# Gated cross-attention and ternary feed-forward: V becomes the stationary operand, its store moves to ScalarE, results are transposed back later

**Trace summary.** How to read it: one execution, slowest core, us unless ns; L and a number is a source line. 1 busy time by engine, 2 the same in 40 slices (tenths; PEclk the granted TensorE clock), 3 DMA queues, 4 the chain that set the end, 5 groups by cost and what they waited for, 6 DMA issues and landing times. The chain is left out here.

```text
span 403.9 us, 16818 instructions
## 1 busy us (share of the span) xinstructions
PE 366.2 (91%) x6616; PEld 314.0 (78%) x6616; DVE 288.2 (71%) x876; ACT 217.0 (54%) x357; POOL 254.6 (63%) x353
## 2 busy tenths in 40 slices
PE   1866999999999999999999999478699999999996
PEld 1755888888888888888888888356489898989886
DVE  8956798897897898898898887625255656465553
ACT  1424665565566566566557557213665757575750
POOL 7627365865855855855856824340879878786554
PEclk9969999999999999999999999958789999999996
DMA  5633333232332332342242012000000101010112
GB/s 151 151 91 76 81 86 80 71 95 60 82 92 52 84 97 52 80 102 52 78 104 53 17 43 56 2 2 2 2 1 28 54 26 52 26 52 28 52 32 73
DMA packets 56501, 24.40 MB, mean 60 GB/s; under 512 B 28752, under 2 KB 54288, under 8 KB 56464
## 3 DMA queue, kind: packets, MB, share of 16 engines
q1 hardware_dynamic: 55408, 23.48, 23.0%
q10 hardware_dynamic: 1056, 0.39, 0.4%
HBM read 11.27 MB, written 4.19 MB: 38 GB/s over the span
## 5 line engine op out<-in xcount | busy, mean ns | idle before, releaser
L476 ACT ACTIVATE prob<-ps_q,exp_sb 128x512 f32<-128x512 f32 x128 | 92.5, 773 | 94.2 <-PE ps_q L919 84.8
L662 DVE TENSOR_REDUCE nmax<-ps_s 128x8 f32<-128x512 f32 x128 | 82.3, 685 | 10.7 <-PE ps_s L893 7.7
L931 PE MATMUL ps_o<-v_b,prob 128*64 128x54 f32 x2048 | 73.8, 226 | 0.6 <-ACT prob L476 0.6
L931 PEld LDWEIGHTS ps_o<-v_b,prob 128*64 128x64 f32 x2048 | 65.6, 139 | 10.5 <-issue 3.3
L348 POOL TENSOR_TENSOR X<-X,attn 128x256 f32 (+1 forms) x32 | 23.4, 732 | 64.5 <-DVE attn L686 64.2
L1071 PE MATMUL ps_o<-wdT,h 128*128 128x128 f32 x496 | 61.1, 282 | 1.0 <-DVE ctx_in L829 0.9
L1071 PEld LDWEIGHTS ps_o<-wdT,h 128*128 128x128 f32 x496 | 58.2, 196 | 1.6 <-issue 1.0
L893 PE MATMUL ps_s<-km,qm 128*128 128x256 f32 x256 | 51.7, 321 | 5.0 <-issue 3.2
L893 PEld LDWEIGHTS ps_s<-km,qm 128*128 128x128 f32 x256 | 36.5, 192 | 19.3 <-DVE v_b L653 7.9
L914 PE MATMUL ps_q<-qm,km 32*64 32x256 f32 x1024 | 44.2, 402 | 5.3 <-DVE xl L733 1.6
L829 DVE SCALAR_TENSOR_TENSOR ctx_in<-ps_o,rs,X 128x128 f32<-128x128 f32 x62 | 17.5, 344 | 32.5 <-POOL rs L424 32.5
(11 more groups left out here) (132 smaller groups left out, 712.0 us busy)
## 6 DMA issues: line engine op xcount, KB each, us to landing
X<-in_x SPq DMA_DIRECT2D x16, 256.0 KB, 2.8
ctx_in<-in_ctx SPq DMA_DIRECT2D x16, 256.0 KB, 3.2
qm<-q SPq DMA_DIRECT2D x64, 64.0 KB, 2.0
km<-k SPq DMA_DIRECT2D x62, 64.0 KB, 2.0
out<-ctx_in SPq DMA_DIRECT2D x15, 256.0 KB, 2.3
mask_rep<-in_mask_BxS_ik SPq DMA_DIRECT2D x32, 64.0 KB, 3.0
wu_in<-in_L_ffn_w_up SPq DMA_DIRECT2D x1, 256.0 KB, 5.3
wd_in<-in_L_ffn_w_down SPq DMA_DIRECT2D x1, 256.0 KB, 6.2
```

The source lines that it names most:

```text
L476: act.activation(prob[:, b].rearrange("p n s -> p (n s)"), ps_q[:, 512 * b:512 * b + 512], ACT.Exp, scale=cols[:, 0:1], bias=cols[:, 1:2]) ...
L662: dve.tensor_reduce(nmax[:, :, :, a], ps_s[:, 512 * (a % 2):512 * (a % 2) + 512].rearrange("p (h b s) -> p h b s", h=2, b=UB), AX.X, ALU.m ...
L931: last = pe.matmul(ps_o[64 * b:64 * b + 64, 512 * pair + 64 * n:512 * pair + 64 * n + VW], prob[:, pair * 2 + b, n, :], v_b[parity][:, at: ...
```

**Starting point.**

| what | value |
|---|---|
| median of 3 runs | 405.8 us (405.63 to 406.14) |
| profiled execution | 405.69 us, span 403.9 us |
| mean granted TensorE clock | 0.958 of full |
| TensorE busy | 366.2 us, 91% |
| VectorE busy | 288.2 us, 71% |
| GpSimd busy | 254.6 us, 63% |
| ScalarE busy | 217.0 us, 54% |
| weighted values (line 931), 2048 products | 73.8 us of TensorE |
| exponentials (line 476), 128 | 92.5 us of ScalarE |

**Computes.**

```
q = layernorm(x) @ Wq.T + bq ; k = ctx @ Wk.T + bk ; v = ctx @ Wv.T + bv   # 16 heads of 8
score = q . k per head, + (-1e10 where mask == 0)
x = x + tanh(g_xattn) * softmax(score) @ v
# feed-forward, RMS-normalised inputs, ternary weights:
x = x + tanh(g_ffn) * ternary(gelu(ternary(layernorm(x), w_up)), w_down)
ternary(x, w) = (x / (rms(x) + 1e-8)) @ (sign(w) * (|w| > 0.5 * mean|w|)).T
```

**Modification.** Five things are changed at once. V (18 columns for a pair of heads: 8 and a column of ones for each) is the stationary operand and prob moves, so the result comes out transposed, four pairs of heads side by side in 32-row strips of ps_o, rows unused by the products cleared once. ScalarE copies this bank into oT_sb between the second and third exponential of the next unit; TensorE transposes it back two units on, between key scores, and VectorE divides then. ScalarE stores V into v_b without a bias, the ones are written once, and GpSimd adds the gated bias of V to X. VectorE adds the bias of k from the third group on. The start and the end are reordered: products whose result isn't used (keep_busy), statistics and norms of the feed-forward stage at other places, the denominators' last steps on VectorE, and the last group's banks and sums of squares moved.

```diff
+def bias_values(g):
+    if isinstance(g, int) and g == 0:
+        pool.wait_ge(s_bvrow, 1)
+    pool.tensor_tensor(X[:, bass.ds(g * GP, GP), :], X[:, bass.ds(g * GP, GP), :],
+                       bv_row[:, :].unsqueeze(1).to_broadcast([P, GP, P]), ALU.add).then_inc(s_xb, 1)
...
 # GpSimd, step of a group
-    residual(g * 2 - 1, 1)
+    residual(g * 2 - 4, 0, g - 2)
+    residual(g * 2 - 3, 1, g - 2)
     layer_norm(g + 3, 1 - parity); mix_keys(g + 3, 1 - parity); key_columns(g + 1, 1 - parity)
-    residual(g * 2, 0)
-    ffn_scalars(g - 1, 1 - parity)
+    bias_values(g + 3)
     # g == GROUPS - 2: ffn_norm(0, 0), ffn_norm(1, 1)
-    # g == GROUPS - 1: ffn_norm(2, 0), ffn_norm(3, 1)
+    # g == GROUPS - 1: ffn_norm(3, 1)
+    ffn_scalars(g - 3, 1 - parity)
+    # g == GROUPS - 2: ffn_norm(2, 0)
...
+def spread_v(g, parity, half):      # ScalarE; was VectorE's, with the bias
+    act.wait_ge(s_v_ps, g * 2 + half + 1)
+    need(act, s_pv_ps, g * 4 - 8 + half * 2 + 2)
+    for c in range(2):
+        rows = slice(64 * c, 64 * c + 64)
+        last = act.copy(v_b[parity][rows, at:at + UB * HP * 2 * VC].rearrange("p (m c e) -> p m c e", c=2, e=VC)[:, :, c, 0:D],
+                        bank[rows, 0:UB * HP * D].rearrange("p (m d) -> p m d", d=D))
+    last.then_inc(s_vb, 1)
+
+def copy_values(u):
+    act.wait_ge(s_pv_ps, u * UP + UP)
+    need(act, s_o_ps, u)
+    act.copy(oT_sb[:, :], ps_o[:, 0:TOK]).then_inc(s_oT, 1)
...
 # exponentials
     for b in range(UB):
+        if b == 2 and not (isinstance(u, int) and u == 0):
+            copy_values(u - 1)
...
+def bias_k(g, parity):              # VectorE, groups 2 on; was ScalarE's
+    dve.wait_ge(s_k_ps, g + 1)
+    dve.wait_ge(d_km[1 - parity], loaded(g - 1, 1 - parity, 64))
+    dve.tensor_tensor(k32[:, :, :, :].rearrange("p u a s -> p a u s"),
+                      ps_m[:, TOK:2 * TOK].rearrange("p (a u s) -> p a u s", a=HQ, u=UP),
+                      b_c[:, 1, :].unsqueeze(2).unsqueeze(3).to_broadcast([P, HQ, UP, 64]), ALU.add).then_inc(s_k32, 1)
...
+def keep_busy(count):
+    for _ in range(count):
+        pe.matmul(ps_o[:, 0:P], ident[:, :], ident[:, :], start=True, stop=True)
...
-def weighted_values(g, parity, unit, pair):
-    for n in range(HP):
-        for b in range(2):
-            last = pe.matmul(ps_o[64 * b:64 * b + 64, 512 * pair + 64 * n:512 * pair + 64 * n + VW],
-                             prob[:, pair * 2 + b, n, :], v_b[parity][:, at:at + VW], start=True, stop=True)
+def weighted_values(g, parity, unit, batches):
+    for b in batches:
+        for n in range(HP):
+            at, row, col = ((unit * UB + b) * HP + n) * 2 * VC, VP * (n % 4), TOK // 2 * (b // 2) + P * (n // 4) + S * (b % 2)
+            last = pe.matmul(ps_o[row:row + 2 * VC, col:col + S], v_b[parity][:, at:at + 2 * VC], prob[:, b, n, :],
+                             start=True, stop=True)
...
+def values_back(u):
+    pe.wait_ge(s_oT, u + 1)
+    need(pe, s_attn, u)
+    for t in range(UP):
+        for half in range(2):
+            last = pe.transpose(ps_o[:, TOK + 2 * P * t + P * half:TOK + 2 * P * t + P * half + P],
+                                oT_sb[:, 2 * P * t + P * half:2 * P * t + P * half + P], ident[:, :])
+    last.then_inc(s_o_ps, 1)
...
 # TensorE, first half of a group's step (the second half alike, for unit 1 and group g + 1)
     key_scores(g, parity, 1, 0); key_scores(g, parity, 1, 1)
-    weighted_values(g - 1, 1 - parity, 1, 1)
+    weighted_values(g - 1, 1 - parity, 1, (2, 3))
     key_scores(g, parity, 1, 2)
+    values_back(g * 2 - 2)
     key_scores(g, parity, 1, 3)
     ...
-    weighted_values(g, parity, 0, 0)
+    weighted_values(g, parity, 0, (0,))
     transpose_maxima(g * 2 + 1)
+    weighted_values(g, parity, 0, (1,))
     project_v(g + 1, 1 - parity, 0)
```

More of the change, by code:

```diff
@@ L139, in program @@
         km = [sb(f"km{i}", [P, UB, UP, HQ, 64], F32R) for i in range(2)]
-        v_b = [sb(f"v_b{i}", [P, BG * HP * 2 * VC + VW]) for i in range(2)]
+        v_b = [sb(f"v_b{i}", [P, BG * HP * 2 * VC]) for i in range(2)]
         exp_sb = [sb(f"exp_sb{i}", [P, BG, 2]) for i in range(2)]
@@ L256, in spread @@
                 sp.wait_ge(s_k32, g + 1)
-                for b in (range(2, UB) if isinstance(g, int) and g == 0 else range(UB)):
+                for b in (range(3, UB) if isinstance(g, int) and g == 0 else range(UB)):
                     rows = slice(32 * b, 32 * b + 32)
@@ L364, in _ @@
             mix_keys(2, 0)
+            for g in range(3):
+                bias_values(g)
             def ffn_scalars(g, parity):
@@ L407, in step, with ffn_root @@
                 if isinstance(g, int) and g == GROUPS - 1:
+                    ffn_norm(3, 1)
+                if known(g, 3, GROUPS):
+                    ffn_scalars(g - 3, 1 - parity)
+                if isinstance(g, int) and g == GROUPS - 2:
                     ffn_norm(2, 0)
[L409 to L415, removed]
+            groups(pool, step, GROUPS, head=4, tail=4)
+            def ffn_root(g):
                 pool.wait_ge(f_ms, g + 1)
+                need(pool, f_eps, g)
                 pool.tensor_tensor(rt[:, :], mean_sq[:, :], half_exp[:, 0:GP], ALU.pow).then_inc(f_rt, 1)
[L418 to L424, removed]
             def ffn_step(i, parity):
                 if exists(i - 2):
-                    ffn_scale(i - 2, parity)
+                    ffn_root(i - 2)
                 if exists(i + 4):
                     ffn_norm(i + 4, parity)
-            residual(GROUPS * 2 - 1, 1)
-            ffn_scalars(GROUPS - 1, 1)
+                if isinstance(i, int) and i < 3:
+                    ffn_scalars(GROUPS - 3 + i, 1 - i % 2)
+            for u in range(GROUPS * 2 - 4, GROUPS * 2):
+                residual(u, u % 2, u // 2)
             groups(pool, ffn_step, GROUPS + 2, head=4, tail=6)
@@ L457, in add_bias @@
             def add_bias(g, parity):
-                for i, (ready, d, to, done) in enumerate(((s_q_ps, d_qm, q32, s_q32), (s_k_ps, d_km, k32, s_k32))):
+                both = ((s_q_ps, d_qm, q32, s_q32), (s_k_ps, d_km, k32, s_k32))
+                for i, (ready, d, to, done) in enumerate(both if isinstance(g, int) and g < 2 else both[:1]):
                     act.wait_ge(ready, g + 1)
@@ L466, in add_bias @@
                     last.then_inc(done, 1)
+            def spread_v(g, parity, half):
+                act.wait_ge(s_v_ps, g * 2 + half + 1)
+                if isinstance(g, int) and g < 2 and half == 0:
+                    act.wait_ge(s_vones, g + 1)
+                need(act, s_pv_ps, g * 4 - 8 + half * 2 + 2)
+                at = half * UB * HP * 2 * VC
+                bank = ps_s[:, 512:1024] if isinstance(g, int) and g == 0 and half == 1 else ps_s[:, 0:512]
+                for c in range(2):
[7 more added lines that the diff above has]
+                act.copy(oT_sb[:, :], ps_o[:, 0:TOK]).then_inc(s_oT, 1)
             def exponentials(g, parity, unit):
@@ L486, in ffn_hi @@
                 act.copy(xh[parity][:, :], ps_m[:, 0:TOK]).then_inc(f_xh, 1)
+            act.wait_ge(s_const, CONSTANTS)
+            act.activation(km[0][:, :, :, :, :].rearrange("p b u a s -> p (b u a s)"),
+                           ones[:, 0:1].to_broadcast([P, UB * UP * HQ * S]), ACT.Copy, scale=0.0).then_inc(s_zero[0], 1)
             act.wait_ge(d_gate, 32)
@@ L494, in _ @@
             act.wait_ge(s_zero[0], 2)
-            for b in range(2):
+            for b in range(3):
                 rows = slice(32 * b, 32 * b + 32)
@@ L502, in step @@
             def step(g, parity):
+                if known(g, 1, GROUPS):
+                    spread_v(g, parity, 1)
                 act.wait_ge(s_exps, g + 1)
@@ L511, in step @@
                     ffn_hi(1, 1)
+                if known(g, 0, GROUPS - 1):
+                    spread_v(g + 1, 1 - parity, 0)
                 exponentials(g, parity, 1)
@@ L526, in gelu @@
                                    ACT.Gelu).then_inc(f_gelu, 1)
+                    if isinstance(g, int) and g == 0 and t == 0:
+                        copy_values(GROUPS * 2 - 1)
             def squares(g, parity):
@@ L535, in ffn_step @@
                     gelu(i, parity)
-                if exists(i + 2):
+                if exists(i + 2) and not (isinstance(i, int) and i == 0):
                     ffn_hi(i + 2, parity)
@@ L615, in _ @@
             last.then_inc(s_mix, 1)
+            dve.wait_ge(s_wT_ps, 1)
+            for i in range(2):
+                dve.tensor_copy((wqT, wkT)[i][:, :].rearrange("p (a d j) -> p a j d", a=HQ, j=HJ),
+                                ps_s[:, P * i:P * i + P].rearrange("p (a j d) -> p a j d", a=HQ, j=HJ)).then_inc(s_wT, 1)
             stats(1, 1)
@@ L620, in _, with clear_values @@
             masked_means(1, 1)
-            dve.memset(wvT[:, :, :, D:VC], 0.0)
-            dve.memset(bv_b[:, :, D:VC], 1.0)
+            dve.wait_ge(s_tanh, 1)
```

(113 more changed lines are left out.)

130 lines of the change are left out of this document (57 added, 73 removed).

**Predicted.** TensorE was taken to bound the attention loop. From 405.8 us, 13 came off for the loop, 6 for the reordered norms at the end and 3 for the start: 384 us, between 371 and 396.

**After the run.** New time over old: 1.047, so slower.

The changed kernel takes 425.24 us (median of 4 runs, 421.73 to 427.59) against 405.85 us (405.63 to 406.14). The ratio is 1.047, 95% interval 1.0397 to 1.0544: slower by 19 us, where 384 us was forecast. The profiled execution took 421.73 us, its span is 419.9 us. It is the fastest of the four, so the traces account for 16.0 us (419.9 against 403.9).

The account below looks back on a forecast made before the run.

Parts of the forecast that it names:

- that TensorE's time in the loop is the sum: Attention loop, 60 to 240 us: TensorE, busy 177.5 of 180 us, bounds it; total is about its time plus idle ends.
- room for the addition of V's bias: Attention loop: GpSimd gains the 512-wide bias and has room for it; no time was charged.
- The loop was forecast to gain 13 us: Attention loop of 16 groups: about 0.8 us gained a group, 13 us in all.
- The way to slower that was named: Loop: 18-column products cost as before, transposes add 15 us, ScalarE's copy delays scores 0.3 us a unit; about 412 us, slower 0.05.
- The price of the products: Attention calls: 18-column products at 20 to 27 ns each, saving 0.2 to 0.4 us a call, 0.8 to 1.6 a group.
- key scores that no longer stand 0.44 us for VectorE's store of V: Loop, twice a group: ScalarE takes over the store early, ending the 0.44 us wait; 0.4 us more gained a group.
- The ends: Start and end of the kernel: filler products and moved setup may return 3 us, reordered norms 6 us.
- The feed-forward stage, said to stay: After the attention loop: apart from the reordered norms, TensorE is at full work there and its time stays.

**Why the prediction was wrong.**

**The main cause.** The changed kernel took 425.2 us, where 384 was forecast and the kernel before takes 405.9, because the change closed a ring of waits between VectorE and GpSimd. The feed-forward variance of a group is written (into f_var) only when GpSimd's f_inv of the group before, the reciprocal that it makes from that group's variance, is done, for f_var has one buffer. The change put both at the end of the same step and moved VectorE's aggregate (the mean and variance that GpSimd's layer norm starts from) behind a wait for TensorE, so that each engine waited for the other once a group. Most of the middle groups took 18.7 us instead of 15.3. With a second f_var buffer alone the kernel took 393.7 us instead of 425.2, with GpSimd's scalars moved to the head of its step instead 396.1, and the kernel before with this tie alone took 440.3 us in its lowest run and 450.4 in the median of four, instead of 405.9. So the tie, not the new products, the copy or the transposes, made the kernel slower: it costs 31.6 us, more than the whole loss of 19.4, and the rest of the change is a gain of 12.

A third way out wasn't run. The wait asks for f_inv, the last of GpSimd's five steps, but only the first of them, f_root, reads f_var. In the turn shown f_root ended at 160.42 us and f_inv at 162.30, and VectorE had sat idle 1.76 us when f_var started. A wait for f_root would take out most of that idle time; this is an estimate from the one turn.

**The step that failed: that TensorE's time in the loop is the sum.** The forecast took TensorE as the bound, since it was busy 177.5 of 180 us, and VectorE and GpSimd as having room, at 154 and 117. Busy time says how much an engine does, not when it must have done it. GpSimd, 65% busy, was said to have room for the addition of V's bias, 1.28 us a group. In the ring it made the turn longer: left out from the fourth group on, the kernel took 406.9 us in its one run, 18 us less than the changed kernel's median. I listed what each engine gains and loses, and didn't follow which group's result each moved wait asks for. The full diff had it: variance for g - 2 on VectorE, scalars for g - 3 on GpSimd, and a wait of one for the other. The loop was forecast to gain 13 us; its eleven middle groups lost 29.0. The ring ran through TensorE too. With VectorE's aggregate put back ahead of its wait for TensorE's transposed maxima, and the ring otherwise closed, the kernel took 408.4 us.

**The way to slower that was named was another one.** It had 18-column products costing as much as before and the copy between exponentials delaying scores, 412 us, at 0.05. Its terms don't add up to that: 405.8 with the transposes' 15 us and 0.3 us a unit, 10 us, is 430, and about 413 only if the gains at the ends and from V's store and projection are kept, where it says that the ends' are lost. The products got cheaper and the copy held nothing up that the runs could show: with a second f_var buffer and VectorE's feed-forward statistics earlier in the step the kernel took 380.2 us, with every copy and transpose in place.

**The price of the products was right in direction and too high.** Forecast were 20 to 27 ns for an 18-column product; 32 of them load in 0.47 us, 15 ns each, against 1.01 us for 32 with 64 columns in the kernel before. Four calls a group save 2.2 us of load time instead of 0.8 to 1.6. The transposes back cost 0.46 us for four, as taken. The Trainium skill, "TensorE: Matmul & The Clock Gate", section "LDWEIGHTS (loading the stationary operand)", has a load scale with its columns, at P / 1.2 ns. By that rule 18 columns take 15 ns, and the trace agrees; 64 columns would take 53, where the trace of the kernel before has 32 from load to load, so there the measurement decides.

The forecast also gave 0.4 us a group to key scores that no longer stand 0.44 us for VectorE's store of V. That wait was read from the row of weight loads. The row of the products themselves has 5.0 us idle before key scores in the whole kernel before, so little of it was time in which the products stood still. What the move of the store gained wasn't run alone.

**A second order effect on VectorE.** Even untied, the loop wasn't bound by TensorE: with the second buffer it waited 1.4 to 1.7 us a group for maxima that stood behind two sets of statistics, and the group took 15.5 us, no less than before. With those statistics moved to the middle of the step the group took 14.1 us and the kernel 380.2. That loop gains 1.2 us a group, more than the 0.8 forecast. The forecast of 384 us was thus within reach of the change's instructions, and not of their order. How much of the 25.7 us between that kernel and the one before belongs to V as the stationary operand, to its store on ScalarE or to the ends wasn't run separately.

**The ends.** The start and the first three groups gained 7.7 us where 3 were forecast for the start. The last group but one, in which TensorE had waited for the feed-forward rows, gave back 9.0 where 6 were forecast. The feed-forward stage, said to stay, took 4.5 us longer. There the trace of the changed kernel shows TensorE waiting twice for VectorE's output, 6.9 us in all, and the two runs of 32 products after these waits taking 6.1 and 5.5 us instead of 3.84, at a mean granted clock of 0.61 and 0.68. GpSimd takes the last groups' f_root and f_inv ahead of the first group's rt, so rt starts at 317.3 us though mean_sq was there at 311.5. That is read from the trace; no run tried it. It is no part of the ring: in the kernel with two f_var buffers this stage takes 124.1 us too.

**The clock made the hold dearer.** In the turn shown TensorE sat idle 3.4 us, and then its granted clock fell from 1.00 to 0.50 (1.2 GHz). Windows of the changed kernel, with each engine's busy time and the granted clock:

```profile
163.50:165.00 1.50, 0.13 (x1) 0.14 (x2) 1.35 (x5) 0.00 (x0) 0.17 (x1) 1.00 0.35 86
165.00:166.50 1.50, 1.50 (x13) 1.50 (x14) 1.50 (x3) 0.60 (x2) 0.00 (x0) 0.88 0.00 0
166.50:168.00 1.50, 1.50 (x9) 1.50 (x8) 1.08 (x4) 1.50 (x3) 0.00 (x0) 0.50 0.00 0
168.00:169.50 1.50, 1.50 (x33) 0.89 (x35) 0.19 (x1) 0.90 (x2) 0.00 (x0) 0.50 0.00 0
```

Eight products took 1.91 us where they take 1.06 at 2.4 GHz. From the first transpose back after the wait to the next query scores it is 5.1 us, and 3.7 us in the kernel with two buffers, where TensorE waited 1.6 us and the clock stayed at 1.00. So of the 3.2 us a group between those two, 1.8 are the longer wait and 1.4 the clock. The turns of the changed kernel bear this out: the clock fell at eight of the ten held groups. The seven turns that led from there to another hold take 18.5 to 19.0 us. In the other two held groups TensorE had waited 3.4 and 3.2 us, the clock stayed at 1.00, and the turns take 17.3 and 16.9.

The lower clock could lengthen the turn because the ring led through TensorE: VectorE's aggregate stood behind a copy of TensorE's transposed maxima, for which VectorE waited 0.7 to 1.7 us in the seven turns with the lower clock, 0.24 and 0.43 us in the two without, and 0.24 us in the kernel with two buffers.

**What to carry to other kernels.**

When work moves between steps of a software pipeline, write down for each wait which step's result it asks for and where in its own program the producer makes it. If engine A waits at the end of its step for what B makes at the end of the same step, and B's step begins with something of A's, both chains add up to the period however idle either engine is. A single small buffer (here 8 values a partition) can be that tie. Let such a wait ask for the last reader of the buffer, and not for the end of all that follows from it. Look in the timeline for two engines that each wait once a group for the other. In such a ring each piece taken out shortens the turn, whatever the busy share of its engine, and a second buffer or an earlier place in the order opens it. Look also for a third engine that the ring leads through: here it was TensorE, and its lower clock after the hold made the hold longer.

**What the runs showed beside it.**

In every held turn of the ring f_var took 0.68 us, and mostly 0.17 to 0.20 us in the kernel with two buffers. In the turn shown it started at 162.33, just after GpSimd's 0.7 us addition at 162.26, and ended as the first of these did. The Trainium skill, "SBUF — State Buffer", section "Who interferes with whom", says that a VectorE instruction with two SBUF inputs contends with a GpSimd instruction that reads SBUF, and that the order of issue decides which of the two is blocked. The trace agrees: released by f_inv, f_var started 0.07 us after GpSimd's next instruction in each of the ten held turns. By the two durations this made the turn some 0.5 us longer, which is an estimate. In the kernel before with the tie alone no GpSimd instruction ran beside it, and f_var took 0.17 us after the same wait.

Leaving out GpSimd's 1.28 us a group gained 18 us and moving an aggregate of 0.37 us gained 17 (425.2 to 408.4). The busy shares of the two engines foretell neither number. In the first the granted clock fell in four groups of the loop, in the second in two, instead of eight. The second is a wait for TensorE that left the ring: in the turn shown VectorE was done with its work ahead of that wait at 167.74 us, and the aggregate started at 169.65, 1.9 us later.
